# Relu in place in PSUM, one PSUM operand per vector subtraction, and every sixth group turned on the tensor engine

## Chip, cores and metric

One NeuronCore of a Trainium2 chip runs the whole kernel. The metric is the device time of one execution in microseconds; the profile adds the span from the first to the last instruction of one profiled execution. "Faster" or "slower" below means a lower or higher device time than that of the kernel before.

## What is computed

A graph layer with a residual and a layer norm, in float32: 100,000 nodes of 256 features, 25,000 edges sorted by `dst`.

```python
def mlp(h):
    return jax.nn.relu(h @ w1 + b1) @ w2 + b2
row, col = (edge_index[0], edge_index[1])      # src, dst
msgs = mlp(x[col])
agg = jax.ops.segment_sum(msgs, row, num_segments=x.shape[0])
out = mlp(x + agg)
x = _layernorm(x + out, axis=-1)
```

The kernel uses that most nodes have no edge: for such a node `mlp(x + agg)` is `mlp(x)`, which is also its message.

## The kernel before

Rows go in groups of 512 (128 partitions by J = 4). There are three stages.

**Sorting** (about the first 100 us): the vector engine (DVE) sorts the edges by `src`. The change doesn't touch it.

**Node stage** (NG = 196 groups, about 100 to 1375 us). For each group `x` is loaded twice by SyncE's queue: as it is (`xs`) and turned, features on partitions, from a copy that the host has turned (`xtt`, from the input `xt`). A float32 product is made of three float32r products, so each operand is split in a high part (rounded to float32r) and a low part (the difference). One step of the loop does, for neighbouring groups:
- TensorE (PE): `layer1` of group g into `node_hid_ps[g % 2]` (12 matmuls of 512 columns, L298), then `layer2` of group g-1 into the one `out_ps` (28 matmuls of 256 columns, L305 and L307).
- ScalarE (ACT): copies `out_ps` to `ms` (L402, the message), two Relus from PSUM to `hid` (L408), between them `xth`, the high part of a later group (L393), then two of the four normalisations of `ys` (L416) and a square root (L422).
- GpSimd (POOL): the other two normalisations (L253), an indirect DMA that gathers `x` rows of edge sources (L243), `hh`, the high part of `hid` (L262), and an indirect DMA that looks up `dst` (L236).
- DVE: `hl` = `hid` - `hh` (L600), `ys` = `ms` + `xs` (L608), reciprocal and shift of the layer norm (L589, L591), the row statistics (L580, L584), and `xtl`, the low part of the next group (L622).

**Edge stage** (EG = 49 groups, about 1375 us to the end). POOL issues, for each group, four indirect DMAs that gather messages (`md`, L288) and four that scatter finished rows of an older group (L279); it scatters group i-7 (BEHIND = 7) ahead of gathering group i. PE turns `md` into `xt_ps` and the source rows `xs` into `hid2_ps` (L314), DVE scans the messages along the sorted edges (L656), adds `x` (L663, `x2`), splits (L669), and PE and ACT run the two layers; hh is ACT's here (L454), `hl` is DVE's (L640), `ys` = `out_ps` + `xs` (L634).

Each engine's order is written out by hand; semaphores named after what is done (`n_hh`, `e_y`) tie them. Three of these waits matter here: PE's layer 2 of group m waits for `n_hl` of m and, before it overwrites `out_ps`, for `n_msg` of m-1; POOL's `hh` waits for both Relus; DVE's `hl` waits for `hh`.

Of the kernel before, what the change touches and what calls it, by code (L numbers as in the profile page):

```python
# [13 lines left out]
ROWS = J * P  # L14


def gnn_kernel(nc, x, xt, src, dst, w1, w2, b1, b2, out):
# [23 lines left out]
    with ExitStack() as ctx:  # L41
# [44 lines left out]
        hid = sb("hid", [P, 2, KD, ROWS])  # L86
# [10 lines left out]
        agg, x2 = xtt[:, 0:2], xtt[:, 2:4]  # L97
# [21 lines left out]
        n_high, n_low, n_layer1, n_relu, n_hh, n_hl, n_layer2, n_msg = (  # L119
            sem(n) for n in ("n_high", "n_low", "n_layer1", "n_relu", "n_hh", "n_hl", "n_layer2", "n_msg"))  # L120
# [99 lines left out]
        def _(pool):  # L220
# [27 lines left out]
            for g in range(NG + 3):  # L248
                m = g - 3
                if m >= 0:  # L250
                    pool.wait_ge(n_shift, m + 1)
                    for j in range(2, J):
# [3 lines left out]
                if g < ET:  # L256
                    fetch_source(g)
# [60 lines left out]
        def _(pe):  # L318
# [24 lines left out]
            for g in range(NG + 1):  # L343
                if g < NG:
# [12 lines left out]
            pe.wait_ge(n_relu, KD * NG)  # L357
# [358 lines left out]
```

## Time and profile before

| | us |
|---|---|
| device time, median of 3 runs (1940.36 to 1947.16) | 1944.53 |
| device time of the profiled execution | 1952.93 |
| its span, first to last instruction | 1951.1 |
| PE busy in the span | 1702.9 (87%) |
| DVE busy | 1596.8 (82%) |
| POOL busy | 1496.5 (77%) |
| ACT busy | 1161.9 (60%) |

Busy time counts an instruction from its start to its end. Matmuls overlap in the pipeline, so the start of one to the start of the next says what one costs. An instruction that is held up by something other than a semaphore, as by another engine's access, shows as a longer instruction, not as idle time. Busy shares are means over three unlike stages, so each stage is read for itself.

### The profile page before, as it was taken

What the parts mean: (1) busy time and instruction counts of PE and PEld (TensorE: products, weight loads), DVE (VectorE), ACT (ScalarE), POOL (GpSimd) and SP (SyncE); (2) the same over time, 40 slices, a digit from 0 to 9 for tenths busy, and PEclk for the clock granted to TensorE, in tenths of its full rate; (3) what the DMA queues carried; (4) which work ended last, traced back from release to release, by engine and by line L of the source; (5) the groups of instructions that cost most, each with busy time, mean ns of one, the idle gap of its engine ahead of it and who ended that gap; (6) DMA issues with size and microseconds to landing.
All of it is one profiled execution on the core that took longest, in us unless ns stands there. A gap on an engine that the chain in (4) does not pass through costs nothing. (4 is left out here: it accounts for less than half of the span.)

```text
span 1951.1 us, 32019 instructions
## 1 busy us (share of the span) xinstructions
PE 1702.9 (87%) x10618; PEld 1512.0 (77%) x10618; DVE 1596.8 (82%) x3690; ACT 1161.9 (60%) x1815; POOL 1496.5 (77%) x1387
## 2 busy tenths in 40 slices
PE   0199999999999999999999999999587877878875
PEld 0078888888888888888888888888477777777764
DVE  7878888888888888888888888888598788788784
ACT  0057676676767676767676667666355455544543
POOL 0068888888888888888888888888767777777775
PEclk9999999999999999999999999999899999989997
DMA  2079999999999999999999999997745455455531
GB/s 102 0 275 371 363 369 370 366 369 367 367 366 369 362 368 367 358 360 368 366 365 365 363 366 367 369 367 287 267 146 165 152 164 164 152 161 165 159 107 65
DMA packets 169533, 551.84 MB, mean 283 GB/s; under 512 B 31002, under 2 KB 31338, under 8 KB 169368
## 3 DMA queue, kind: packets, MB, share of 16 engines
q1 hardware_dynamic: 134872, 475.46, 67.1%
q0 software_dynamic: 34496, 74.32, 11.4%
q8 instruction: 85, 1.39, 0.3%
q14 instruction: 80, 0.66, 0.1%
HBM read 295.93 MB, written 256.64 MB: 283 GB/s over the span
## 5 line engine op out<-in xcount | busy, mean ns | idle before, releaser
L307 PE MATMUL out_ps<-w2h,hl 128*128 128x256 f32 x1960 | 558.0, 285 | 0.0
L307 PE MATMUL out_ps<-w2l,hh 128*128 128x256 f32 x1960 | 553.8, 283 | 0.0
L307 PE MATMUL out_ps<-w2h,hh 128*128 128x256 f32 x1960 | 551.6, 281 | 0.0
L298 PE MATMUL hid_ps<-xth,w1h 128*128 128x512 f32 x980 | 417.5, 426 | 16.9 <-DVE xtl L622 8.1
L408 ACT ACTIVATE hid<-hid_ps,b1c 128x512 f32<-128x512 f32 x392 | 270.5, 690 | 231.2 <-PE hid_ps L298 231.2
L236 POOL DMA_INDIRECT dst_idx<-in_dst_dram,edge_idx x196 | 379.6, 1937 | 31.1 <-issue 31.1
L600 DVE TENSOR_TENSOR hl<-hid,hh 128x1024 fp32r<-128x1024 f32 x196 | 240.1, 1225 | 187.5 <-POOL hh L262 187.5
L298 PE MATMUL hid_ps<-xth,w1l 128*128 128x512 f32 x980 | 391.7, 400 | 0.0
L298 PE MATMUL hid_ps<-xtl,w1h 128*128 128x512 f32 x980 | 391.1, 399 | 0.0
L307 PEld LDWEIGHTS out_ps<-w2h,hh 128*128 128x128 f32 x1960 | 369.2, 188 | 10.7
L307 PEld LDWEIGHTS out_ps<-w2l,hh 128*128 128x128 f32 x1960 | 370.6, 189 | 0.0
L307 PEld LDWEIGHTS out_ps<-w2h,hl 128*128 128x128 f32 x1960 | 370.1, 189 | 0.0
L580 DVE BATCH_NORM_STATS2 stats<-ys 128x6 f32<-128x256 f32 x980 | 344.0, 413 | 0.3 <-issue 0.3
L253 POOL TENSOR_SCALAR ys<-ys,rstd,shift 128x256 f32<-128x256 f32 x392 | 214.3, 554 | 142.6 <-DVE shift L591 142.6
L402 ACT COPY ms<-out_ps 128x1024 f32<-128x1024 f32 x196 | 199.3, 1017 | 165.6 <-PE out_ps L307 165.6
L243 POOL DMA_INDIRECT xg<-in_x_dram,read_idx x196 | 195.7, 999 | 127.1 <-DVE edge_idx L561 96.1
L262 POOL CAST hh<-hid 128x1024 fp32r<-128x1024 f32 x196 | 277.7, 1417 | 8.7 <-ACT hid L408 8.5
L305 PE MATMUL out_ps<-b2parts,ones 128*128 128x256 f32 x980 | 274.4, 280 | 4.8 <-DVE hl L640 2.4
L279 POOL DMA_INDIRECT out_dram<-ys,out_idx x196 | 218.0, 1112 | 78.6 <-issue 50.2
L298 PEld LDWEIGHTS hid_ps<-xth,w1h 128*128 128x128 f32 x980 | 189.1, 193 | 88.7 <-DVE xtl L622 53.1
L288 POOL DMA_INDIRECT md<-messages,dst_idx x196 | 208.9, 1066 | 59.6 <-issue 55.1
L608 DVE TENSOR_TENSOR ys<-ms,xs 128x1024 f32<-128x1024 f32 x196 | 238.9, 1219 | 2.2 <-ACT ms L402 2.2
(90 smaller groups left out, 2442.1 us busy)
## 6 DMA issues: line engine op xcount, KB each, us to landing
xtt<-in_xt_dram SPq DMA_DIRECT2D x196, 512.0 KB
messages<-ms SPq DMA_DIRECT2D x196, 512.0 KB, 6.5
xs<-in_x_dram SPq DMA_DIRECT2D x195, 512.0 KB, 5.7
out_dram<-ys SPq DMA_DIRECT2D x195, 512.0 KB
sources<-xg SPq DMA_DIRECT2D x49, 512.0 KB, 8.4
xs<-sources SPq DMA_DIRECT2D x49, 512.0 KB, 3.7
same<-same_row SPq DMA_DIRECT2D x49, 256.0 KB, 3.7
xg<-in_x_dram,read_idx POOLq DMA_INDIRECT x196
```

The lines of the kernel that those rows point to most:

```text
L236: pool.indirect_dma_start(dst_idx[:, t:t + 1], None, dst, bass.IndirectOffsetOnAxis(ap=edge_idx[:, t:t + 1], axis=0)).then_inc(p_dst, 16)
L253: last = pool.tensor_scalar(ys[:, m % NY, j, :], ys[:, m % NY, j, :], rstd[:, m % 3, j:j + 1], shift[:, m % 3, j:j + 1], ALU.mult, ALU.add)
L262: pool.tensor_copy(hh[:, g % 2, :, :], hid[:, g % 2, :, :]).then_inc(n_hh, 1)
L279: pool.indirect_dma_start(out, bass.IndirectOffsetOnAxis(ap=out_idx[:, t:t + 1], axis=0), ys[:, n, j, :], None, bounds_check=N - 1, oob_is ...
L288: pool.indirect_dma_start(md[:, n, j, :], None, messages, bass.IndirectOffsetOnAxis(ap=dst_idx[:, t:t + 1], axis=0)).then_inc(e_md[n], 16)
L298: done = nc.tensor.matmul(to[:, m, :], w[:, k, m * P:(m + 1) * P], v[:, n, k, :], start=(at == 0), stop=(at == len(parts) - 1))
L305: nc.tensor.matmul(out_ps[:, j, :], ones[:], b2parts[:], start=True, stop=False)
L307: done = nc.tensor.matmul(out_ps[:, j, :], v[:, n, k, j * P:(j + 1) * P], w[:, k, :], start=False, stop=(at == len(parts) - 1))
L408: nc.scalar.activation(hid[:, g % 2, m, :], node_hid_ps[g % 2][:, m, :], ACT.Relu, bias=b1c[:, m:m + 1]).then_inc(n_relu, 1)
L580: last = dve.bn_stats(stats[:, m % 2, j, :], ys[:, m % NY, j, :])
L600: dve.tensor_tensor(hl[:, k % 2, :, :], hid[:, k % 2, :, :], hh[:, k % 2, :, :].bitcast(F32), ALU.subtract).then_inc(n_hl, 1)
L608: dve.tensor_tensor(ys[:, m % NY, :, :], ms[:, m % NV, :, :], xs[:, m % NX, :, :], ALU.add).then_inc(n_y, 1)
```

## The change

- Relu writes back into the PSUM tile it reads; the tile `hid` is gone.
- In the node stage `hh` is made by ACT out of PSUM instead of by POOL out of SBUF. POOL does three of the four normalisations and ACT one (AJ = 1). POOL's gather stands first in its loop.
- DVE's `hl` reads PSUM and `hh`; `ys` of the node stage reads `out_ps` instead of `ms`, still after ACT's copy of it (`n_msg`), and PE's layer 2 now waits for that `ys` (`n_y`) instead of for the copy. `xtl` is moved ahead of the row statistics.
- Every sixth group (32 of 196) has no host-turned copy: PE turns it from `xs` into `xt_ps` with 8 transposes ahead of a layer 1, and ACT and DVE split it from there.
- In the edge stage `x2` is written in place in `hid2_ps` and split from there; PE runs layer 1 ahead of the transposes; DVE and ACT are put in another order.

The core of the diff:

```diff
@@ sync: load_node @@
-                if s >= NT:
-                    sp.wait_ge(n_low, s - NT + 1)
-                sp.dma_start(xtt[:, s % NT, :, :], xt[s]).then_inc(n_xt[s % NT], 16)
+                if from_host(s):
+                    c = copy_of(s)
+                    if c >= NT:
+                        sp.wait_ge(n_low, group_of(c - NT) + 1)
+                    sp.dma_start(xtt[:, c % NT, :, :], xt[c]).then_inc(n_xt[c % NT], 16)
@@ gpsimd, node loop @@
+                if g < ET:
+                    fetch_source(g)
                 m = g - 3
                 if m >= 0:
                     pool.wait_ge(n_shift, m + 1)
-                    for j in range(2, J):
+                    for j in range(AJ, J):
...
-                if g < NG:
-                    pool.wait_ge(n_relu, KD * (g + 1))
-                    if g >= 2:
-                        pool.wait_ge(n_layer2, g - 1)
-                    pool.tensor_copy(hh[:, g % 2, :, :], hid[:, g % 2, :, :]).then_inc(n_hh, 1)
@@ tensor, node loop @@
+                t = g + 2
+                if 0 <= t < NG and not from_host(t):
+                    pe.wait_ge(n_x[t % NX], 16 * (t // NX + 1))
+                    if t >= TURN:
+                        pe.wait_ge(n_low, t - TURN + 1)
+                    transposes(xt_ps, xs, t % NX).then_inc(n_turned, 1)
...
-                        pe.wait_ge(n_relu, KD * (g - 1))
+                        pe.wait_ge(n_hl, g - 1)
...
-                        pe.wait_ge(n_msg, m)
+                        pe.wait_ge(n_y, m)
                     layer2(m % 2).then_inc(n_layer2, 1)
@@ tensor, edge loop: layer1 moved ahead of the transposes @@
-                        pe.wait_ge(e_x2, t)
+                        pe.wait_ge(e_low, t)
                     transposes(hid2_ps, xs, t % NX).then_inc(e_turned_x, 1)
@@ scalar, node loop @@
-                        act.wait_ge(n_y, m - NV + 1)
...
-                        nc.scalar.activation(hid[:, g % 2, m, :], node_hid_ps[g % 2][:, m, :], ACT.Relu,
+                        nc.scalar.activation(node_hid_ps[g % 2][:, m, :], node_hid_ps[g % 2][:, m, :], ACT.Relu,
...
+                if 0 <= g < NG:
+                    act.wait_ge(n_relu, KD * (g + 1))
+                    if g >= 2:
+                        act.wait_ge(n_layer2, g - 1)
+                    nc.scalar.copy(hh[:, g % 2, :, :], node_hid_ps[g % 2][:]).then_inc(n_hh, 1)
...
-                    for j in range(2):
+                    for j in range(AJ):
@@ vector, node loop @@
-                    dve.tensor_tensor(hl[:, k % 2, :, :], hid[:, k % 2, :, :], hh[:, k % 2, :, :].bitcast(F32),
+                    dve.tensor_tensor(hl[:, k % 2, :, :], node_hid_ps[k % 2][:], hh[:, k % 2, :, :].bitcast(F32),
...
-                    dve.tensor_tensor(ys[:, m % NY, :, :], ms[:, m % NV, :, :], xs[:, m % NX, :, :],
-                                      ALU.add).then_inc(n_y, 1)
+                    dve.tensor_tensor(ys[:, m % NY, :, :], out_ps[:], xs[:, m % NX, :, :], ALU.add).then_inc(n_y, 1)
@@ vector, edge loop @@
+                    dve.tensor_tensor(xtl[:, k % 2, :, :], hid2_ps[:], xth[:, k % 3, :, :].bitcast(F32),
+                                      ALU.subtract).then_inc(e_low, 1)
...
+                    dve.tensor_tensor(hl[:, i % 2, :, :], hid_ps[:], hh[:, i % 2, :, :].bitcast(F32),
+                                      ALU.subtract).then_inc(e_hl, 1)
...
-                    dve.tensor_tensor(x2[:, t % 2, :, :], hid2_ps[:], agg[:, t % 2, :, :], ALU.add).then_inc(e_x2, 1)
+                    dve.tensor_tensor(hid2_ps[:], hid2_ps[:], agg[:, t % 2, :, :], ALU.add).then_inc(e_x2, 1)
```

On ACT, one step in the middle of the node stage, before the change:

```order
L402 COPY ms<-out_ps 128x1024
L408 ACTIVATE hid<-hid_ps,b1c 128x512
L393 CAST xth<-xtt 128x1024
L408 ACTIVATE hid<-hid_ps,b1c 128x512
L416 ACTIVATE ys<-ys,shift,rstd 128x256 x2
L422 ACTIVATE std<-mv,eps 128x4
```

The same step after the change:

```order
L423 COPY ms<-out_ps 128x1024
L427 ACTIVATE hid_ps<-hid_ps,b1c 128x512
L415 CAST xth<-xtt 128x1024
L427 ACTIVATE hid_ps<-hid_ps,b1c 128x512
L435 CAST hh<-hid_ps 128x1024
L440 ACTIVATE ys<-ys,shift,rstd 128x256
L446 ACTIVATE std<-mv,eps 128x4
```

The cast that makes `hh` has come in behind the second Relu, and one normalisation has gone.

On DVE, one step in the middle of the node stage, before the change:

```order
L600 TENSOR_TENSOR hl<-hid,hh 128x1024
L608 TENSOR_TENSOR ys<-ms,xs 128x1024
L589 RECIPROCAL rstd<-std 128x4
L591 SCALAR_TENSOR_TENSOR shift<-mv,rstd 128x4
L580 BN_STATS stats<-ys 128x6 x4
L584 BN_AGGR mv<-stats 128x2 x4
L622 TENSOR_TENSOR xtl<-xtt,xth 128x1024
```

The same step after the change:

```order
L620 TENSOR_TENSOR hl<-hid_ps,hh 128x1024
L628 TENSOR_TENSOR ys<-out_ps,xs 128x1024
L609 RECIPROCAL rstd<-std 128x4
L611 SCALAR_TENSOR_TENSOR shift<-mv,rstd 128x4
L637 TENSOR_TENSOR xtl<-xtt,xth 128x1024
L600 BN_STATS stats<-ys 128x6 x4
L604 BN_AGGR mv<-stats 128x2 x4
```

`xtl` now follows `shift` directly, and the first two subtractions and additions read one operand in PSUM; `xtl` still reads two in SBUF, except in a turned group.

On DVE, one step in the middle of the edge stage, before the change:

```order
L634 TENSOR_TENSOR ys<-out_ps,xs 128x1024
L640 TENSOR_TENSOR hl<-hid,hh 128x1024
L589 RECIPROCAL rstd<-std 128x4
L591 SCALAR_TENSOR_TENSOR shift<-mv,rstd 128x4
L580 BN_STATS stats<-ys 128x6 x4
L584 BN_AGGR mv<-stats 128x2 x4
L656 SCALAR_TENSOR_TENSOR xtt<-same,xtt,xt_ps 128x512 x2
L663 TENSOR_TENSOR xtt<-hid2_ps,xtt 128x1024
L669 TENSOR_TENSOR xtl<-xtt,xth 128x1024
```

The same step after the change:

```order
L654 TENSOR_TENSOR ys<-out_ps,xs 128x1024
L660 TENSOR_TENSOR xtl<-hid2_ps,xth 128x1024
L609 RECIPROCAL rstd<-std 128x4
L611 SCALAR_TENSOR_TENSOR shift<-mv,rstd 128x4
L674 SCALAR_TENSOR_TENSOR xtt<-same,xtt,xt_ps 128x512 x2
L680 TENSOR_TENSOR hl<-hid_ps,hh 128x1024
L600 BN_STATS stats<-ys 128x6 x4
L604 BN_AGGR mv<-stats 128x2 x4
L687 TENSOR_TENSOR hid2_ps<-hid2_ps,xtt 128x1024
```

`xtl` has moved to second place, `hl` behind the scan and the addition of `x` to the end, and each now has one operand in PSUM (the tile `xtt` in these rows is `agg` and `x2`, which lie in it).

## Rows read from the trace of the kernel before

**Rows 1.** Busy time by stretch: us, PE, PEld, DVE, ACT, POOL, clock, DMA, GB/s.
```profile
110.00:1370.00 1260.00, 1242.45 (x7789) 1099.71 (x7788) 1063.94 (x2523) 874.43 (x1358) 1060.46 (x972) 1.00 0.98 360
1430.00:1910.00 480.00, 385.03 (x2402) 350.02 (x2401) 389.14 (x690) 243.11 (x388) 375.70 (x343) 0.91 0.49 154
```
**Rows 2.** The line of ACT's message copy: min/median/max ns, first and last start.
```profile
L402 ACT COPY ms<-out_ps x196: 1012/1016/1024, 114.2 to 1373.7; 128x1024 f32<-128x1024 f32 x196
```
**Rows 3.** Timeline of DVE, node stage: start, duration (us), engine, line, idle before.
```profile
792.31 1.23 DVE L600 TENSOR_TENSOR hl<-hid,hh 128x1024 fp32r<-128x1024 f32 x1 [0.93 <-POOL hh L262]
793.45 1.22 DVE L608 TENSOR_TENSOR ys<-ms,xs 128x1024 f32<-128x1024 f32 x1
...
794.79 0.16 DVE L591 SCALAR_TENSOR_TENSOR shift<-mv,rstd 128x4 f32<-128x4 f32 x1
794.90 1.40 DVE L580 BATCH_NORM_STATS2 stats<-ys 128x6 f32<-128x256 f32 x4
...
796.63 1.20 DVE L622 TENSOR_TENSOR xtl<-xtt,xth 128x1024 fp32r<-128x1024 f32 x1
798.76 1.23 DVE L600 TENSOR_TENSOR hl<-hid,hh 128x1024 fp32r<-128x1024 f32 x1 [0.93 <-POOL hh L262]
```
**Rows 4.** Timeline of POOL, the same step.
```profile
795.06 1.10 POOL L253 TENSOR_SCALAR ys<-ys,rstd,shift 128x256 f32<-128x256 f32 x2 [0.68 <-DVE shift L591]
796.30 0.98 POOL L243 DMA_INDIRECT xg<-in_x_dram,read_idx  x1
797.29 1.44 POOL L262 CAST hh<-hid 128x1024 fp32r<-128x1024 f32 x1
798.88 1.94 POOL L236 DMA_INDIRECT dst_idx<-in_dst_dram,edge_idx  x1 [0.16 <-issue]
```
**Rows 5.** Timeline of ACT, the same stretch.
```profile
792.07 1.02 ACT L402 COPY ms<-out_ps 128x1024 f32<-128x1024 f32 x1 [1.36 <-PE out_ps L307]
...
798.18 1.01 ACT L402 COPY ms<-out_ps 128x1024 f32<-128x1024 f32 x1 [1.14 <-PE out_ps L307]
799.58 0.69 ACT L408 ACTIVATE hid<-hid_ps,b1c 128x512 f32<-128x512 f32 x1 [0.38 <-PE hid_ps L298]
...
801.11 0.69 ACT L408 ACTIVATE hid<-hid_ps,b1c 128x512 f32<-128x512 f32 x1
...
804.33 1.01 ACT L402 COPY ms<-out_ps 128x1024 f32<-128x1024 f32 x1 [0.83 <-PE out_ps L307]
```
**Rows 6.** Timeline of PE: first matmul of a layer 1 and of the following layer 2.
```profile
797.99 0.39 PE L298 MATMUL hid_ps<-xth,w1h 128*128 128x512 f32 x1
...
800.78 0.28 PE L305 MATMUL out_ps<-b2parts,ones 128*128 128x256 f32 x1
```
**Rows 7.** Timeline of DVE, node stage: a longer low part of x.
```profile
731.24 2.44 DVE L622 TENSOR_TENSOR xtl<-xtt,xth 128x1024 fp32r<-128x1024 f32 x1
```
**Rows 8.** Timeline of POOL in the edge stage: two neighbouring gathers.
```profile
1514.26 0.99 POOL L288 DMA_INDIRECT md<-messages,dst_idx  x1 [0.30 <-issue]
1515.56 1.93 POOL L288 DMA_INDIRECT md<-messages,dst_idx  x1 [0.30 <-issue]
```
**Rows 9.** Timeline of DVE at the same place.
```profile
1515.44 1.21 DVE L669 TENSOR_TENSOR xtl<-xtt,xth 128x1024 fp32r<-128x1024 f32 x1
```
**Rows 10.** The lines of POOL's scatters and gathers: min/median/max ns, first and last start.
```profile
L279 POOL DMA_INDIRECT out_dram<-ys,out_idx x196: 982/1011/2068, 1428.1 to 1944.0; - x196
L288 POOL DMA_INDIRECT md<-messages,dst_idx x196: 942/962/1952, 1380.1 to 1898.0; - x196
```
**Rows 11.** The line of the edge stage's addition out of PSUM.
```profile
L634 DVE TENSOR_TENSOR ys<-out_ps,xs x49: 1218/1224/1225, 1413.7 to 1930.6; 128x1024 f32<-128x1024 f32 x49
```
**Rows 12.** Timeline of PE in the edge stage: two sets of 8 transposes, then layer 1.
```profile
1609.89 1.09 PE L314 MATMUL xt_ps<-ident,md 128*128 128x128 f32 x8 [2.88 <-DMA md<-messages,dst_idx]
1610.82 1.04 PE L314 MATMUL hid_ps<-ident,xs 128*128 128x128 f32 x8
1611.61 0.47 PE L298 MATMUL hid_ps<-xth,w1h 128*128 128x512 f32 x1
```

More of the change, by code:

```diff
@@ L145, in uses, with from_host, copy_of, group_of @@
             return len(range(slot, n, slots))
+        def from_host(g):
+            return g % TURN != TURN - 1
+        def copy_of(g):
+            return g - (g + 1) // TURN
+        def group_of(c):
+            return c + c // (TURN - 1)
+        def turned_here(g):
+            return (g + 1) // TURN
         @block.sync
@@ L353, in _ @@
                     if m >= 1:
[L354 removed]
+                        pe.wait_ge(n_y, m)
                     layer2(m % 2).then_inc(n_layer2, 1)
[L357 removed]
+            pe.wait_ge(n_hl, NG)
             pe.wait_ge(n_low, NG)
             for i in range(-2, EG + 1):
+                if 0 <= i < EG:
+                    pe.wait_ge(e_low, i + 1)
+                    if i >= 1:
+                        pe.wait_ge(e_hl, i)
+                    for m in range(KD):
+                        layer1(hid_ps, i % 3, i % 2, m).then_inc(e_layer1, 1)
                 t = i + 2
@@ L389, in round_x @@
             def round_x(t):
-                act.wait_ge(n_xt[t % NT], 16 * (t // NT + 1))
+                if from_host(t):
+                    act.wait_ge(n_xt[copy_of(t) % NT], 16 * (copy_of(t) // NT + 1))
+                else:
+                    act.wait_ge(n_turned, turned_here(t))
                 if t >= 3:
                     act.wait_ge(n_layer1, KD * (t - 2))
-                nc.scalar.copy(xth[:, t % 3, :, :], xtt[:, t % NT, :, :]).then_inc(n_high, 1)
+                columns = xtt[:, copy_of(t) % NT, :, :] if from_host(t) else xt_ps[:]
+                nc.scalar.copy(xth[:, t % 3, :, :], columns).then_inc(n_high, 1)
             for g in range(-2, NG + 3):
@@ L431, in _ @@
                         act.wait_ge(n_layer1, KD * NG)
-                    nc.scalar.copy(xth[:, k % 3, :, :], x2[:, k % 2, :, :]).then_inc(e_high, 1)
+                    nc.scalar.copy(xth[:, k % 3, :, :], hid2_ps[:]).then_inc(e_high, 1)
+                if 0 <= i < EG:
+                    for m in range(KD):
+                        act.wait_ge(e_layer1, KD * i + m + 1)
+                        nc.scalar.activation(hid_ps[:, m, :], hid_ps[:, m, :], ACT.Relu,
+                                             bias=b1c[:, m:m + 1]).then_inc(e_relu, 1)
+                    act.wait_ge(e_relu, KD * (i + 1))
+                    if i < 2:
+                        act.wait_ge(n_layer2, NG)
+                    else:
+                        act.wait_ge(e_layer2, i - 1)
+                    nc.scalar.copy(hh[:, i % 2, :, :], hid_ps[:]).then_inc(e_hh, 1)
                 m = i - 3
@@ L439, in _ @@
                     last.then_inc(e_norm, 1)
-                if 0 <= i < EG:
-                    for m in range(KD):
-                        act.wait_ge(e_layer1, KD * i + m + 1)
-                        if m == 0 and i < 2:
-                            act.wait_ge(n_hl, NG)
-                        elif m == 0:
-                            act.wait_ge(e_hl, i - 1)
-                        nc.scalar.activation(hid[:, i % 2, m, :], hid_ps[:, m, :], ACT.Relu,
-                                             bias=b1c[:, m:m + 1]).then_inc(e_relu, 1)
-                    act.wait_ge(e_relu, KD * (i + 1))
-                    if i < 2:
-                        act.wait_ge(n_layer2, NG)
-                    else:
-                        act.wait_ge(e_layer2, i - 1)
-                    nc.scalar.copy(hh[:, i % 2, :, :], hid[:, i % 2, :, :]).then_inc(e_hh, 1)
                 m = i - 2
@@ L697 @@
         "xt": _np.ascontiguousarray(
-            padded.reshape(groups, P, J, kd, P).transpose(0, 4, 3, 2, 1).reshape(groups, P, kd, rows)),
+            padded.reshape(groups, P, J, kd, P).transpose(0, 4, 3, 2, 1).reshape(groups, P, kd, rows)[
+                [g for g in range(groups) if g % TURN != TURN - 1]]),
         "src": listed(_np.asarray(inputs["src"]), n),
```

71 lines of the change are left out of this document (28 added, 43 removed).

## The prediction

> **What bounds the kernel now.** I read the busy time by stretch first, to part the stages; then the timelines of one step on each engine; then, for the edge stage, POOL alone.
>
> The two stages have different limits [rows 1]. In the node stage PE is busy nearly all the time, at full clock, but busy overlaps, so the distance of steps has to be read. ACT's message copies run from 114.2 to 1373.7 us [rows 2]: 195 distances in 1259.5 us, 6.459 us each. That isn't PE's own rate. In a stretch just after a longer step PE has work in store and runs with no wait: the copies that follow its layer 2 are 6.11 and 6.15 us apart [rows 5], 6.13 on average. In the same stretch DVE starts its `hl` every 6.45 us [rows 3]. So DVE is what is slow, and it isn't slow by its work: from `hl` at 792.31 to the end of `xtl` at 797.83 are 5.52 us, and then it waits 0.93 us for POOL's `hh` [rows 3]. POOL's `hh` starts at 797.29, while `xtl` runs, and ends at 798.73, 0.90 us after `xtl` [rows 4]; POOL was not late, it was held while DVE read. The loop is 5.52 + 0.93 = 6.45 us: DVE waits for a cast that DVE's own subtraction has held up. PE loses the rest, 0.33 us per step.
>
> In the edge stage POOL is the limit, without slack. From 1430 to 1910 us it is busy 375.70 us in 343 calls [rows 1]; the other 104.3 us are 0.304 us per call, the 0.30 us of issue that stands before each [rows 8]. Eight calls make a group: 42.9 groups, 11.2 us each. DVE has 389.14 / 42.9 = 9.07 us of work per group, PE 9.0. What stretches POOL is again DVE: a gather that starts 0.12 us after a subtraction L669 takes 1.93 us where its neighbour took 0.99 [rows 8, 9].
>
> **The change, part by part.**
>
> *`hh` to ACT, out of PSUM.* The 0.93 us wait goes, since ACT's read of PSUM isn't held by `xtl`. What comes next is ACT's own time. By its row the second Relu starts 3.12 us after layer 1 began (797.99 to 801.11) [rows 5, 6] and ends at 3.81; the cast of 1024 out of PSUM is priced like the copy of 1024 out of PSUM, 1.02 us [rows 2], so `hh` is there at about 4.9 us. DVE is then at the end of its statistics and `hl` has until the next layer 2, 8.9 us, to be done: 4 us for 1.23. The cast adds 1.0 us to ACT and a normalisation less takes some 0.5 off; ACT has waits of 1.14 and 0.38 us in this step [rows 5]. Cost on the path: nothing, while these waits cover it.
>
> *Relu in place.* No row shows ACT writing PSUM. The nearest is the present Relu, 0.69 us out of PSUM into SBUF [rows 5]; I take that. Upwards: the wait of 0.38 us ahead of the first Relu is for layer 1 and can't be used; of the other, 1.14 us, the cast less a normalisation take 0.52, so 0.6 us stay, 0.3 for each Relu. Downwards a faster Relu gains nothing, since ACT isn't the limit.
>
> *`ys` out of PSUM, and PE waiting for it.* This is the added wait. Behind PE's wait stand the 28 matmuls of layer 2, and behind them all later steps. The chain is: layer 2 ends, ACT copies, DVE adds, the next layer 2 may start. The copy runs 798.18 to 799.19; the addition, 1.22 us in SBUF [rows 3] and 1.224 us with one operand in PSUM [rows 11], would end at 800.4; PE wants to go on at 800.78 [rows 6]. About 0.3 us to spare with the steps between engines taken off. DVE is free for it, since `hl` is now done earlier. Nothing on the path, but it is the thinnest cover here.
>
> *Three normalisations on POOL.* The third adds 0.55 us (1.10 for two) and the cast of 1.44 goes [rows 4]: POOL has 1.65 + 0.98 + 1.94 and about 0.5 of issue, 5.1 us in a step of 6.1. But `xtl`, still with two operands in SBUF, now follows `shift` at once, and `shift` is what releases POOL. Today DVE's next instruction starts at 794.90, POOL's at 795.06 [rows 3, 4]: DVE is 0.16 us ahead, and POOL should be the one that is held, by about 1.1 us, to 6.2 us. That is below the mean step that comes out here (6.28), so it costs nothing.
>
> *Every sixth group turned.* PE gets 8 transposes in 32 of the steps; in the edge stage such a set takes 0.93 us to the next set and 0.79 us to the first matmul of layer 1 [rows 12]. I take 0.93: 32 x 0.93 = 29.8 us, all on PE's path, because nothing else of PE's is idle once its waits are gone. In return 32 of 196 loads of 512 KB go. The stage moves 360 GB/s with the DMA engines 98% busy [rows 1], that is 2.33 MB per step of 6.459 us; 0.086 MB less per step is 2.24 MB, which at today's 360 GB/s would take 6.22 us. PE's mean step, 6.13 + 29.8/196 = 6.28 us, is longer, so transfers stay hidden; without the turning they would have asked for 6.46 us. The turned group reads `xs` four steps earlier than now; that load is released by a `ys` eight groups older, so some 20 us stay for it.
>
> Node stage: 196 x 6.13 + 29.8 = 1231.3 us against 196 x 6.459 = 1266.0. **Minus 34.7 us.** Bounds: 6.11 and 0.79 give minus 43; the waits that PE has now kept in full give plus 30 (rival C).
>
> *Edge stage, one operand in PSUM.* L640 and L669 were the two subtractions with both operands in SBUF; both read PSUM now. The scans and L663 and L634, which already read PSUM, keep their time (1.224 us for L634 [rows 11]), so DVE stays at 9.07 us. POOL's calls fall to what they take when not held: medians 1.011 and 0.962 us, minima 0.982 and 0.942 [rows 10]. For 343 calls the mean of the medians gives 375.7 - 338.4 = 37 us, that of the minima 46 us. I take **minus 40 us**, all on the path, since POOL has no idle time there. POOL's group is then 8 x (0.98 + 0.304) = 10.3 us, still above DVE's 9.07, so POOL goes on setting the pace. If the 49 calls outside the stretch gain as much as by the minima, 6 us more.
>
> *Edge stage, the order.* `x2` is done last in DVE's step, ACT rounds it, and `xtl` is second in the next, behind a `ys` of 1.22 us that covers the rounding. DVE's writing of `x2` into PSUM has no row; nearest is the same addition into SBUF, about 1.22 us [rows 11]; there is 1.2 us of room per group before DVE sets the pace. Normalising comes behind Relu and `hh` on ACT, 2.4 us later (two of 0.69, one of 1.02); layer 1 comes earlier on PE, which gives that back, and POOL scatters a group only 7 after gathering it. Nothing.
>
> The sum: minus 34.7 and minus 40 are minus 75 us. The profiled execution took 1952.93 us, of which 1951.1 are the span; it would be 1878. It lies 8.4 us above the median of the runs, in no one stage that I can name, so I take the difference off the median: 1944.5 - 75 = 1870 us.
>
> **The rivals.**
>
> *A. POOL gets ahead of `xtl`, and DVE is held: slower.* That this happens is seen: at 731.24 an `xtl` took 2.44 us where it takes 1.20 [rows 7, 3]. In the new order three normalisations are released at the moment when `xtl` starts, with 0.16 us between them. If POOL wins each time and goes through all three, DVE's step is 5.52 + 1.65 = 7.17 us in 164 groups (7.06, PE's, in the 32 turned): 1402 us, plus 136; with the edge stage's minus 40, 2040 us. Held for one normalisation DVE needs 6.07 us and nothing is lost; for two, 6.62 us: 1950 us, no change. So it ends slower from about 1.1 us of holding per step. Against it: DVE's start comes first by the rows. 10%, of which 7% slower.
>
> *B. The calls of the edge stage stay long.* If POOL is held by something else that runs at the same time, the edge stage gives nothing: 1944.5 - 35 = 1910 us. Against it: the long call started inside a subtraction with two SBUF operands, and its neighbour did not [rows 8, 9]. The Trainium skill ("SBUF — State Buffer", section "Who interferes with whom") says that a DVE instruction with two SBUF inputs contends with a GpSimd instruction that reads SBUF, and infers that it doesn't hold up the making of DMA descriptors; by that inference the edge stage would gain nothing. The trace speaks against the inference (1.93 us against 0.99). 10%.
>
> *C. PE's waits stay, in another place.* The chain of copy and addition has 0.3 us to spare; if its end comes 0.6 us later than I reckon, PE waits 0.3 us per step as now and the transposes come on top: node stage plus 30, edge minus 40: 1935 us. 8%.
>
> *D. ACT becomes the limit.* If a Relu into PSUM took 1.18 us instead of 0.69, a step would be 2 x 0.49 less the 0.6 us of slack longer, 0.38 us, and the 75 us gone; at 1.5 us it is 1.0 us per step, 200 us: about 2070. The Trainium skill ("ScalarE: Activation LUTs", section "Step-by-step: what each stage is for") calls PSUM the lower-latency destination for ACT. No row here shows it. A doubling of one instruction's time by its target alone has no sign in any row: 3%.
>
> **How the numbers follow.** Forecast 1870 us, 69%; A 10%, B 10%, C 8%, D 3%. The lower end: node minus 43, edge minus 46 and 6 more, 1849 us. The upper end takes in B and C: 1935 us; A and D are left out. A measurement of this kernel can tell about 0.3% from no change. Faster by more: 69 + 10 + most of C, 86%; within: the mild form of A and some of C, 5%; slower: 9%.
>
> **What would show it.** In the profile after: no wait of DVE for `hh` of 0.93 us; message copies 6.1 us apart, 7.1 in turned steps; PE's first matmul of layer 2 without a wait for `ys` (C if there is one); `xtl` at 1.2 us and POOL's first normalisation lengthened instead (A if the other way round); POOL's scatters and gathers at 0.95 to 1.0 us in the mean, POOL still without idle time from the first scatter on (B if they keep 1.1); the Relu at 0.7 us or less (D). I am wrong if DVE's PSUM reads cost much more than 1.22 us, or if another load comes late because the transfers don't keep up.

## The result, and the profile after

The changed kernel takes 1883.12 us (median of 4 runs, 1882.78 to 1883.43) against 1945.85 us for the kernel before, run beside it (4 runs, 1940.36 to 1954.33). The ratio is 0.9674 with an interval of 0.9638 to 0.971: **faster by 3.3%**. The forecast was 1870 us, the range 1849 to 1935. Of the two profiled executions one took 1952.93 us (before) and the other 1883.04 us (after), a difference of 69.9 us where the forecast's sum was 75.

Busy time by stretch after, columns as in [rows 1]: us, PE, PEld, DVE, ACT, POOL, clock, DMA, GB/s.

```profile
110.00:1330.00 1220.00, 1220.00 (x8038) 1114.80 (x8039) 1055.62 (x2521) 967.86 (x1359) 831.69 (x964) 1.00 0.97 358
1400.00:1840.00 440.00, 363.43 (x2425) 325.19 (x2424) 386.45 (x698) 233.78 (x387) 335.26 (x343) 0.97 0.53 167
```

In the node stage PE now has no gap at all (1220.00 of 1220.00 us). In the edge stage POOL's 335.26 us and 343 gaps of 0.304 us are 439.5 of 440 us: it is still the limit there, with less to do than in [rows 1]. The lines of the operations that changed come next: min/median/max ns of one, first and last start.

```profile
L423 ACT COPY ms<-out_ps x196: 996/1015/1017, 113.5 to 1338.5; 128x1024 f32<-128x1024 f32 x196
L427 ACT ACTIVATE hid_ps<-hid_ps,b1c x392: 654/662/673, 105.3 to 1327.7; 128x512 f32<-128x512 f32 x196
L435 ACT CAST hh<-hid_ps x196: 1013/1016/1020, 107.5 to 1328.4; 128x1024 fp32r<-128x1024 f32 x196
L637 DVE TENSOR_TENSOR xtl<-xtt,xth x164: 1215/1224/1459, 101.0 to 1321.2; 128x1024 fp32r<-128x1024 f32 x164
L272 POOL TENSOR_SCALAR ys<-ys,rstd,shift x588: 544/551/1511, 122.3 to 1344.8; 128x256 f32<-128x256 f32 x196
L253 POOL DMA_INDIRECT dst_idx<-in_dst_dram,edge_idx x196: 944/983/992, 100.4 to 1329.3; - x196
L687 DVE TENSOR_TENSOR hid_ps<-hid_ps,xtt x49: 1204/1206/1233, 1360.6 to 1840.0; 128x1024 f32<-128x1024 f32 x49
```

The message copies run from 113.5 to 1338.5 us, 1225.0 / 195 = 6.282 us apart, against 6.459 [rows 2]. The last one starts 35.2 us earlier than before; from there to the end of the span are 542.4 us instead of 577.4, another 35.0 us. These two are the whole gain. One step on DVE, to be laid beside [rows 3] (start, duration, engine, line, idle before):

```profile
604.12 1.23 DVE L628 TENSOR_TENSOR ys<-out_ps,xs 128x1024 f32<-128x1024 f32 x1 [0.65 <-ACT ms L423]
605.47 0.16 DVE L611 SCALAR_TENSOR_TENSOR shift<-mv,rstd 128x4 f32<-128x4 f32 x1
605.54 1.22 DVE L637 TENSOR_TENSOR xtl<-xtt,xth 128x1024 fp32r<-128x1024 f32 x1
606.69 1.40 DVE L600 BATCH_NORM_STATS2 stats<-ys 128x6 f32<-128x256 f32 x4
608.41 1.19 DVE L620 TENSOR_TENSOR hl<-hid_ps,hh 128x1024 fp32r<-128x1024 f32 x1
610.26 1.23 DVE L628 TENSOR_TENSOR ys<-out_ps,xs 128x1024 f32<-128x1024 f32 x1 [0.65 <-ACT ms L423]
```

The wait of 0.93 us for `hh` is gone; `hl` starts without one. DVE waits 0.65 us for ACT's copy, which hangs on PE's layer 2: DVE follows PE now. The two additions are 6.14 us apart. The same step on POOL, and then on PE, the first matmul of a layer 1 and of the layer 2 behind it:

```profile
605.73 2.54 POOL L272 TENSOR_SCALAR ys<-ys,rstd,shift 128x256 f32<-128x256 f32 x3 [1.20 <-DVE shift L611]
608.43 0.98 POOL L253 DMA_INDIRECT dst_idx<-in_dst_dram,edge_idx  x1 [0.16 <-issue]
609.72 0.95 POOL L260 DMA_INDIRECT xg<-in_x_dram,read_idx  x1 [0.30 <-issue]
```

```profile
602.88 0.40 PE L310 MATMUL hid_ps<-xth,w1h 128*128 128x512 f32 x1
...
605.68 0.28 PE L317 MATMUL out_ps<-b2parts,ones 128*128 128x256 f32 x1
```

POOL's three normalisations take 2.54 us instead of 3 x 0.55, since `xtl` runs beside the first; `xtl` keeps its 1.22 us. The lookup of `dst` has come down from 1.94 us [rows 4] to 0.98. PE goes from layer 1 to layer 2 in 2.80 us, as before (2.79 [rows 6]): it doesn't wait for `ys`.

The edge stage, in the page's list of the costliest groups (count, busy us, mean ns, idle before), before:

```profile
L279 POOL DMA_INDIRECT out_dram<-ys,out_idx x196 | 218.0, 1112 | 78.6 <-issue 50.2
L288 POOL DMA_INDIRECT md<-messages,dst_idx x196 | 208.9, 1066 | 59.6 <-issue 55.1
```

and after:

```profile
L291 POOL DMA_INDIRECT out_dram<-ys,out_idx x196 | 195.6, 998 | 86.6 <-issue 59.7
L300 POOL DMA_INDIRECT md<-messages,dst_idx x196 | 187.7, 958 | 59.6 <-issue 57.7
```

The 392 calls went from 426.9 to 383.3 us, 43.6 less. But the idle time ahead of the scatters rose from 78.6 to 86.6 us. Of either, some 59 us (196 x 0.30) are the issue that stands before each call; what rose lies in one place, ahead of the first scatter. POOL's timeline there, before and after:

```profile
1428.14 1.02 POOL L279 DMA_INDIRECT out_dram<-ys,out_idx  x1 [11.30 <-ACT ys L437]
```

```profile
1379.25 0.95 POOL L300 DMA_INDIRECT md<-messages,dst_idx  x1 [0.30 <-issue]
...
1400.51 1.02 POOL L291 DMA_INDIRECT out_dram<-ys,out_idx  x1 [20.32 <-ACT ys L472]
```

POOL has gathered its seven groups and waits for the first finished group: 20.32 us instead of 11.30. That is 9.0 us more; the other waits ahead of scatters shrank by 1. So 43.6 us gained and 8.0 given back leave 35.6 us, against the 35.0 that the stage gained. Not all of the 9.0 us is a longer path. From the start of the last message copy (1373.7 us before, 1338.5 after) to the first scatter are 54.5 us before and 62.0 after, 7.5 more; for the rest POOL only comes to its wait sooner, since its 28 gathers ahead of it take 26.5 us in the sum instead of 28.6.

### The profile page after: what moved, and what is told of

Same layout as the page of the kernel before. It is cut to its first block, busy times and chain, and to the rows that moved or that the text cites. A ratio compares the mean times of both kernels' runs of the same rounds, so it can differ in the third digit from the quotient of the medians.

```text
span 1880.9 us, 32287 instructions
## 1 busy us (share of the span) xinstructions
PE 1661.9 (88%) x10874; PEld 1504.3 (80%) x10874; DVE 1586.6 (84%) x3690; ACT 1247.3 (66%) x1815; POOL 1229.7 (65%) x1387
## 4 chain that ended last, share of the span: by engine, by line
PE 68%; POOL 13%; issue 9%; DVE 7%; ACT 2%; DMA 1%; POOLq 0%; DVEq 0%
PE out_ps L319 30%; PE hid_ps L310 30%; POOL out_dram L291 7%; POOL md L300 6%; PE out_ps L317 5%; PE xt_ps L326 2%; DVE keys L495 2%; DVE keys L504 1%; DMA md<-messages,dst_idx 1%; DVE turned L495 1%; DVE xtt L674 1%; ACT ys L472 1%; DVE hid_ps L687 0%; DVE hl L680 0%; DVE stats L600 0%
## 5 line engine op out<-in xcount | busy, mean ns | idle before, releaser
L272 POOL TENSOR_SCALAR ys<-ys,rstd,shift 128x256 f32<-128x256 f32 x588 | 465.4, 800 | 311.3 <-DVE shift L611 311.3
L310 PE MATMUL hid_ps<-xth,w1h 128*128 128x512 f32 x980 | 391.1, 399 | 4.6 <-DVE hl L680 2.9
L427 ACT ACTIVATE hid_ps<-hid_ps,b1c 128x512 f32<-128x512 f32 x392 | 259.4, 662 | 195.2 <-PE hid_ps L310 195.2
L628 DVE TENSOR_TENSOR ys<-out_ps,xs 128x1024 f32<-128x1024 f32 x196 | 240.0, 1225 | 152.6 <-ACT ms L423 152.6
L260 POOL DMA_INDIRECT xg<-in_x_dram,read_idx x196 | 185.9, 949 | 155.4 <-DVE edge_idx L581 95.9
L291 POOL DMA_INDIRECT out_dram<-ys,out_idx x196 | 195.6, 998 | 86.6 <-issue 59.7
L620 DVE TENSOR_TENSOR hl<-hid_ps,hh 128x1024 fp32r<-128x1024 f32 x196 | 234.7, 1198 | 9.1 <-ACT hh L435 6.2
L300 POOL DMA_INDIRECT md<-messages,dst_idx x196 | 187.7, 958 | 59.6 <-issue 57.7
L310 PEld LDWEIGHTS hid_ps<-xtl,w1h 128*128 128x128 f32 x980 | 184.9, 189 | 44.0
L253 POOL DMA_INDIRECT dst_idx<-in_dst_dram,edge_idx x196 | 192.7, 983 | 31.4 <-issue 31.3
```

The costliest lines, as they stand in the source:

```text
L253: pool.indirect_dma_start(dst_idx[:, t:t + 1], None, dst, bass.IndirectOffsetOnAxis(ap=edge_idx[:, t:t + 1], axis=0)).then_inc(p_dst, 16)
L272: last = pool.tensor_scalar(ys[:, m % NY, j, :], ys[:, m % NY, j, :], rstd[:, m % 3, j:j + 1], shift[:, m % 3, j:j + 1], ALU.mult, ALU.add)
L291: pool.indirect_dma_start(out, bass.IndirectOffsetOnAxis(ap=out_idx[:, t:t + 1], axis=0), ys[:, n, j, :], None, bounds_check=N - 1, oob_is ...
L300: pool.indirect_dma_start(md[:, n, j, :], None, messages, bass.IndirectOffsetOnAxis(ap=dst_idx[:, t:t + 1], axis=0)).then_inc(e_md[n], 16)
L310: done = nc.tensor.matmul(to[:, m, :], w[:, k, m * P:(m + 1) * P], v[:, n, k, :], start=(at == 0), stop=(at == len(parts) - 1))
L427: nc.scalar.activation(node_hid_ps[g % 2][:, m, :], node_hid_ps[g % 2][:, m, :], ACT.Relu, bias=b1c[:, m:m + 1]).then_inc(n_relu, 1)
```

## The experiments

My theory after the result: (1) the node gain comes from taking `hh` off POOL, and the rest of the node edits bring nothing; the turning costs what it was priced at, and may not be needed; (2) the edge gain comes from PSUM operands, less a longer fill. The rivals: transfers would ask for more without the turning; the edge calls are shorter because of the new order; POOL and DVE contend the other way round. Each run is against the kernel before on the same chip.

| run | median us | ratio to before | interval |
|---|---|---|---|
| edge_sbuf | 1904.99 | 0.9747 | 0.9731 to 0.9763 |
| no_turn | 1855.87 | 0.9496 | 0.948 to 0.9511 |
| hh_pool | 1989.97 | 1.0184 | 1.0167 to 1.0201 |
| behind9 | 1868.55 | 0.9564 | 0.9548 to 0.958 |
| hh_act_only | 1888.93 | 0.9684 | 0.9641 to 0.9728 |
| late_copy2 | 1918.31 | 0.9837 | 0.9794 to 0.9879 |
| pool_first | 1875.75 | 0.9619 | 0.9578 to 0.9661 |
| best | 1841.88 | 0.9441 | 0.94 to 0.9482 |
| pool_first6 | 1877.06 | 0.9611 | 0.9585 to 0.9638 |
| best_copies | 1833.95 | 0.9388 | 0.9362 to 0.9413 |
| xtl_last | 1883.7 | 0.9642 | 0.9616 to 0.9668 |

The first four shared a before of 1953.48 us, the next four 1950.99, the last three 1952.18, each group on another chip. Where a run is set against the changed kernel below, its 1883.12 us above are meant, which weren't measured again on these chips.

### Without the turning

```diff
-TURN = 6
+TURN = 1 << 20
```

> The changed kernel with no group turned on PE: all 196 groups come turned from the host, as before the change. Theory 1 (PE alone sets the node stage's step and the transfers have room): the step is 6.13 us in all groups instead of 6.28 in the mean, 1883 - 30 = about 1853 us, at 379 GB/s. Theory 2 (the DMA engines, 97% busy at 358 GB/s, have no more than some 366 GB/s to give): 2.33 MB per step take 6.37 us or more, 1883 + 17 = 1900 us or slower, with waits for loads or stores on some engine.

Measured: 1855.87 us, 27.3 us faster than the changed kernel. The stretch and the line of the message copy:

```profile
110.00:1300.00 1190.00, 1190.00 (x7761) 1082.48 (x7759) 1050.14 (x2511) 970.54 (x1356) 862.16 (x960) 1.00 1.00 380
```

```profile
L423 ACT COPY ms<-out_ps x196: 995/1015/1015, 114.7 to 1312.1; 128x1024 f32<-128x1024 f32 x196
```

All 196 host copies are loaded and the step is 1197.4 / 195 = 6.14 us. The transfers moved 380 GB/s, where the forecast had taken 360 for a ceiling. PE has no gap in either kernel; the 32 turned groups cost (1225.0 - 1197.4) / 32 = 0.86 us each, and buy nothing. The Trainium skill ("HBM Reference", section "Specifications (TRN2)") says that a core that streams alone gets well above its 358 GB/s share of the memory, about 425; the 380 GB/s here agree.

### Only `hh` moved, in the kernel before

```diff
@@ gpsimd, node loop of the kernel before @@
-                    for j in range(2, J):
+                    for j in range(1, J):
...
-                if g < NG:
-                    pool.wait_ge(n_relu, KD * (g + 1))
-                    if g >= 2:
-                        pool.wait_ge(n_layer2, g - 1)
-                    pool.tensor_copy(hh[:, g % 2, :, :], hid[:, g % 2, :, :]).then_inc(n_hh, 1)
@@ scalar, node loop @@
+                if 0 <= g < NG:
+                    act.wait_ge(n_relu, KD * (g + 1))
+                    if g >= 2:
+                        act.wait_ge(n_layer2, g - 1)
+                    nc.scalar.copy(hh[:, g % 2, :, :], hid[:, g % 2, :, :]).then_inc(n_hh, 1)
...
-                    for j in range(2):
+                    for j in range(1):
```

> The kernel before with one edit, in the node stage alone: ACT makes hh, out of hid in SBUF, and one normalisation; POOL makes three normalisations and no hh. No turning, no operand in PSUM, the old order. Theory (the loop of POOL's held cast and DVE's wait is the whole gain of the node stage): the step falls from 6.46 to PE's 6.13 us, 196 x 0.33 = 65 us less than before, about 1945 - 65 = 1880 us, or a ratio of 0.967. Rival (Relu in place, ys out of PSUM or the earlier xtl are needed too): less than half of it, above 1910 us.

Measured: 1888.93 us (0.9684). Its message copies:

```profile
L397 ACT COPY ms<-out_ps x196: 994/1015/1020, 113.7 to 1310.4; 128x1024 f32<-128x1024 f32 x196
```

The last copy starts 63.3 us earlier than before, with Relu into SBUF and every DVE subtraction of the node stage still reading SBUF. This one edit, the cast to ACT and one normalisation to POOL in exchange, gives the step of 6.14 us; in the changed kernel the turning takes 28 us of that back. Relu in place and the PSUM operands bring the node stage nothing in time.

### `hh` back on POOL, in the changed kernel

```diff
-AJ = 1
+AJ = 2
@@ gpsimd, node loop: order as in the kernel before @@
+                    pool.tensor_copy(hh[:, g % 2, :, :], hid[:, g % 2, :, :]).then_inc(n_hh, 1)
@@ scalar: Relu writes hid, no cast @@
-                    nc.scalar.copy(hh[:, g % 2, :, :], node_hid_ps[g % 2][:]).then_inc(n_hh, 1)
@@ vector @@
-                    dve.tensor_tensor(hl[:, k % 2, :, :], node_hid_ps[k % 2][:], hh[:, k % 2, :, :].bitcast(F32),
+                    dve.tensor_tensor(hl[:, k % 2, :, :], hid[:, k % 2, :, :], hh[:, k % 2, :, :].bitcast(F32),
```

> The changed kernel, but in the node stage Relu writes SBUF, and POOL makes hh out of it and does two normalisations, with POOL's loop as before the change; turning, ys out of PSUM, DVE's order and the edge stage stay as changed. Theory (the loop in which POOL's cast is held by DVE's xtl and DVE then waits for it set the step): DVE waits for hh again, the step is about 6.45 us or, in turned groups, up to 7.1: 1883 + 33 to 55 = 1916 to 1938 us. Rival (the gain came from fewer loads, or from ys and its wait): 1883 us within 5.

Measured: 1989.97 us, 1.8% slower than the kernel before. One step on POOL and the wait of DVE:

```profile
601.39 2.02 POOL L271 TENSOR_SCALAR ys<-ys,rstd,shift 128x256 f32<-128x256 f32 x2 [0.67 <-DVE shift L612]
603.57 0.98 POOL L261 DMA_INDIRECT xg<-in_x_dram,read_idx  x1 [0.16 <-issue]
604.55 1.05 POOL L280 CAST hh<-hid 128x1024 fp32r<-128x1024 f32 x1
...
608.38 2.01 POOL L271 TENSOR_SCALAR ys<-ys,rstd,shift 128x256 f32<-128x256 f32 x2 [0.67 <-DVE shift L612]
```

```profile
605.64 1.23 DVE L621 TENSOR_TENSOR hl<-hid,hh 128x1024 fp32r<-128x1024 f32 x1 [1.47 <-POOL hh L280]
```

The direction was right, the size missed. The cast itself is quick now (1.05 us, not 1.44). What is held is the normalisation ahead of it, 2.02 us for two instead of 1.10, by the early `xtl`; and here it stands in the loop `shift`, normalisation, gather, cast, `hl`, `ys`, `shift`, which takes 6.99 us. So the early `xtl` only goes together with a POOL that nobody waits for.

### The edge stage with its operands in SBUF, in the new order

```diff
-        agg = xtt[:, 0:2]
+        agg, x2 = xtt[:, 0:2], xtt[:, 2:4]
...
-                    dve.tensor_tensor(xtl[:, k % 2, :, :], hid2_ps[:], xth[:, k % 3, :, :].bitcast(F32),
+                    dve.tensor_tensor(xtl[:, k % 2, :, :], x2[:, k % 2, :, :], xth[:, k % 3, :, :].bitcast(F32),
...
-                    dve.tensor_tensor(hl[:, i % 2, :, :], hid_ps[:], hh[:, i % 2, :, :].bitcast(F32),
+                    dve.tensor_tensor(hl[:, i % 2, :, :], hid[:, i % 2, :, :], hh[:, i % 2, :, :].bitcast(F32),
...
-                    dve.tensor_tensor(hid2_ps[:], hid2_ps[:], agg[:, t % 2, :, :], ALU.add).then_inc(e_x2, 1)
+                    dve.tensor_tensor(x2[:, t % 2, :, :], hid2_ps[:], agg[:, t % 2, :, :], ALU.add).then_inc(e_x2, 1)
```

(ACT's Relu and its two casts there follow suit.)

> The changed kernel, but in the edge stage Relu writes an SBUF tile and x2 lies in SBUF again, so that both subtractions of DVE read two SBUF operands; the new order of the engines stays. Theory (a subtraction with two SBUF operands holds up POOL's indirect DMAs): POOL's scatters and gathers go from 0.98 us back to about 1.09 us in the mean, a group from 10.3 to 11.2 us, the node stage stays: 1883 + 40 = about 1923 us. Rival (it was the new order of PE, DVE and ACT that shortened the edge stage): the calls stay at 0.98 us, 1883 us within 5.

Measured: 1904.99 us, 22 us slower than the changed kernel, about midway between theory (1923) and rival (1883). The two groups of calls and the first scatter:

```profile
L301 POOL DMA_INDIRECT md<-messages,dst_idx x196 | 211.6, 1080 | 59.6 <-issue 57.7 <-ACT ys L473 1.2 <-PE xt_ps L327 0.6
L292 POOL DMA_INDIRECT out_dram<-ys,out_idx x196 | 199.9, 1020 | 81.0 <-issue 60.0 <-ACT ys L473 20.7 <-DMA out_dram<-ys,out_idx 0.3
1401.49 1.02 POOL L292 DMA_INDIRECT out_dram<-ys,out_idx  x1 [16.14 <-ACT ys L473]
```

Together 411.5 us: between 426.9 (before) and 383.3 (after). So the order alone takes 15.4 us off the calls, and the operands, in the new order, another 28.2.

The traces show how the two go together. In the kernel before, 92 of the 392 calls start while a subtraction with two SBUF operands runs. 69 of them take more than 1.2 us, and all 69 start in its first 0.9 us; the 300 calls that start elsewhere take 1.02 us at most. The 92 take 1.448 us in the mean against 0.979 of the others, 43 us more in all: nearly the whole of the 43.6 us. In the changed kernel 86 calls start in the first 0.9 us of one of these subtractions, now with an operand in PSUM, and none takes more than 1.02 us. In the present run as many calls as before start beside a subtraction (90), but only 39 in its first 0.9 us instead of 74, and 36 are long instead of 69. So both gains have one cause, the two SBUF operands; the new order only moves calls out of their way. PSUM operands in the old order weren't run; an estimate from this count is that they would have brought the 43 us by themselves.

From the start of the last message copy (1339.9 us) to the first scatter are 61.6 us here, against 54.5 before (54.0 in hh_act_only, which has the old order too) and 62.0 in the changed kernel. So the longer path is the order's: 7.1 us, and 0.4 for the operands. The further rise of the wait from 16.14 to 20.32 us comes from POOL's 28 gathers, which take 30.3 us here and 26.5 in the changed kernel.

The Trainium skill ("SBUF — State Buffer", section "Who interferes with whom") says that a DVE instruction with at most one SBUF input, outside its two-port modes, doesn't contend with GpSimd; the 86 calls agree. It infers that two SBUF inputs leave the making of descriptors alone. The calls as a whole are held here, but each also reads its row numbers (`dst_idx`, `out_idx`) from SBUF, and no run parts the two.

### The fill: scatter nine groups behind

```diff
-        BEHIND = 7
+        BEHIND = 9
```

> The changed kernel with BEHIND = 9 instead of 7: POOL gathers two more groups before its first scatter. Theory (the 20.3 us in which POOL waits for the first normalised group are lost time, since POOL has no slack after it): two gathers of 5.0 us each move into that wait, minus 10 us, and the waits of 5.0, 1.3 and 1.4 us near the end go too: 1866 to 1873 us. Rival (the wait is only moved: DVE now waits for scatters before it may write ys again, or the chain after the last gather sets the end): 1883 us or more.

Measured: 1868.55 us, 14.6 us faster. POOL ahead of its first scatter:

```profile
1386.15 0.94 POOL L300 DMA_INDIRECT md<-messages,dst_idx  x1 [2.59 <-PE xt_ps L326]
...
1398.48 1.03 POOL L291 DMA_INDIRECT out_dram<-ys,out_idx  x1 [7.63 <-ACT ys L472]
```

It waits 2.59 + 7.63 = 10.2 us instead of 20.3, and spends the time between on gathers that it would have to make anyway. The first scatter comes no sooner (61.7 us after the last message copy, 62.0 in the changed kernel): the path of the first group is as long as it was, but half of the wait is now filled with work. Over the whole stage the idle time ahead of gathers and scatters is 61.8 + 69.7 = 131.5 us instead of 59.6 + 86.6 = 146.2: 14.7 us less, which is the whole gain.

### How thin the cover of layer 2 is

```diff
                     act.wait_ge(n_layer2, m + 1)
+                    for a in range(2):
+                        nc.scalar.activation(spare[:, m, a:a + 1], onesf[:, 0:1], ACT.Sqrt, bias=eps[:, 0:1])
```

> The changed kernel with two small Sqrt instructions of ACT (128x1, not used) ahead of each message copy in the node stage, so that the copy, and behind it ys and PE's next layer 2, come some 0.4 to 0.6 us later. Theory (the cover of that chain is about 0.3 us, and what goes beyond it is waited for by PE): PE waits 0.1 to 0.3 us for ys in the 164 steps without transposes, 16 to 50 us more than 1883: 1900 to 1933 us; no wait in turned steps. Rival (the cover is thicker, for PE has matmuls in store): within 5 us of 1883.

Measured: 1918.31 us, 35 us slower. ACT in one step, and PE from layer 1 to layer 2:

```profile
605.23 0.48 ACT L423 ACTIVATE spare<-onesf,eps 128x1 f32<-128x1 f32 x2 [0.23 <-PE out_ps L320]
605.62 0.99 ACT L426 COPY ms<-out_ps 128x1024 f32<-128x1024 f32 x1
```

```profile
605.03 0.39 PE L311 MATMUL hid_ps<-xth,w1h 128*128 128x512 f32 x1
...
608.01 0.36 PE L318 MATMUL out_ps<-b2parts,ones 128*128 128x256 f32 x1
```

The copy starts 0.39 us later than it could; layer 2 follows layer 1 by 2.98 us instead of 2.80. So 0.2 us of the delay are covered and the rest is paid in every step that isn't turned: the last copy starts at 1374.2 instead of 1338.5 us, 35.7 / 164 = 0.22 us each.

### POOL ahead of `xtl`

Two small copies, whose result nobody reads, ahead of `xtl`, and then six:

```diff
                 if j < NG:
+                    for a in range(2):
+                        dve.tensor_copy(spare[:, j, a:a + 1], onesf[:, 0:1])
                     dve.wait_ge(n_high, j + 1)
```

> The changed kernel with two small copies of DVE (128x1, not used) between shift and xtl in the node stage, so that POOL's normalisations start ahead of xtl. Theory (whichever of the two reads SBUF first holds the other for one whole instruction): xtl takes up to 0.55 us longer and POOL's first normalisation 0.55 instead of 1.47 us; DVE's step is 5.5 + 0.4 + 0.55 = 6.45 us, above PE's 6.13: about 1883 + 40 us. Rival 1 (POOL goes through all three before DVE gets in): xtl 2.8 us, step 7.5 us, 1883 + 200 us or more. Rival 2 (DVE isn't held): xtl stays at 1.22 us, step 6.13 us, 1883 us within 5.

> The changed kernel with six small copies of DVE (128x1, not used) between shift and xtl; with two of them xtl still started 0.05 us ahead of POOL's normalisations. Six put it some 0.3 us behind. Theory (whichever starts first holds the other for one instruction): POOL's first normalisation takes 0.55 us instead of 1.5, xtl 1.2 + 0.3 to 0.5 us; DVE's step is about 6.4 us against PE's 6.13: 1883 + 30 to 50 us. Rival 1 (POOL goes through all three before DVE gets in): xtl 2.6 us, step 7.4 us, 1883 + 200 us. Rival 2 (DVE is never held by a normalisation): xtl 1.22 us, step about 6.13 us, 1883 us within 8.

Measured: 1875.75 and 1877.06 us. With two copies the race isn't turned round: `xtl` starts 0.05 us ahead of POOL and POOL is held. With six POOL's record starts first:

```profile
603.55 1.21 DVE L640 TENSOR_TENSOR xtl<-xtt,xth 128x1024 fp32r<-128x1024 f32 x1
```

```profile
603.37 2.74 POOL L273 TENSOR_SCALAR ys<-ys,rstd,shift 128x256 f32<-128x256 f32 x3 [0.96 <-DVE shift L612]
```

POOL is still the one that is held (2.74 us for three, where 1.65 is free) and `xtl` keeps its 1.21: starting 0.18 us ahead isn't enough to hold DVE. So DVE isn't held, as rival 2 of both runs had it. What neither theory nor rivals expected is that both are faster than the changed kernel, by 7.4 and 6.1 us, and in the node stage: the last message copies start at 1330.6 and 1330.9 us instead of 1338.5. In a step without turning, layer 2's 28 matmuls took 3.30 us instead of 3.33 (starts in PE's timeline), and the steps were 6.09 us apart instead of 6.13. On one chip the four executions of pool_first6 took 1875.03 to 1878.63 us and those of xtl_last (below) 1883.27 to 1883.98, so the difference is no matter of chips. Why more work on DVE makes PE quicker isn't settled; that `xtl` comes later isn't enough, since in xtl_last it comes later still.

### `xtl` back behind the statistics

```diff
+                if 0 <= m < NG:
+                    if m >= 3:
+                        dve.wait_ge(n_norm_a, m - 2)
+                        dve.wait_ge(n_norm_p, m - 2)
+                    row_stats(m, n_y, n_stats, n_mv)
                 j = g + 1
...
-                if 0 <= m < NG:
-                    if m >= 3:
-                        dve.wait_ge(n_norm_a, m - 2)
-                        dve.wait_ge(n_norm_p, m - 2)
-                    row_stats(m, n_y, n_stats, n_mv)
```

> The changed kernel with xtl put back behind the row statistics in the node stage, as before the change. Theory (PE sets the step and everything on DVE and POOL is covered): POOL's first normalisation falls from 1.47 to 0.55 us, and the time stays: 1883 us within 5. Rival (xtl's early place is needed, since PE waits for it, or xtl now holds another of POOL's calls and the step grows): 1890 us or more, with PE waiting for xtl.

Measured: 1883.7 us, no change. Yet no normalisation is held any more:

```profile
L272 POOL TENSOR_SCALAR ys<-ys,rstd,shift x588: 545/552/561, 122.7 to 1345.4; 128x256 f32<-128x256 f32 x196
L253 POOL DMA_INDIRECT dst_idx<-in_dst_dram,edge_idx x196: 944/1847/2022, 100.6 to 1329.9; - x196
```

The longest normalisation is 561 ns instead of 1511. The hold has moved: the `dst` lookup, which now starts beside `xtl`, takes 1847 ns instead of 983. Wherever it falls, it costs nothing while POOL isn't waited for, and the early `xtl` brings nothing.

### The best version

Without the turning and with BEHIND = 9 (best), and the same with the two small copies (best_copies):

```diff
-TURN = 6
+TURN = 1 << 20
...
-        BEHIND = 7
+        BEHIND = 9
```

> The changed kernel without turning and with BEHIND = 9, the two edits that made it faster each by itself (by 27 and 15 us). They are in different stages, so they add up: 1883 - 27 - 15 = about 1841 us. Rival (without turning the node stage ends with a queue of stores, which eats part of the fill that BEHIND = 9 saves): 1846 to 1856 us.

> The fastest version so far (no turning, BEHIND = 9, 1841.9 us) with the two small DVE copies between shift and xtl that took 7 us off the changed kernel. Theory (the copies move DVE's and ACT's accesses against PE's matmuls, and layer 2's 28 matmuls then take 3.30 instead of 3.33 us, whatever the rest does): 196 x 0.04 = 7 us less, about 1834 us. Rival (the copies changed something about the turned steps only): 1842 us within 3.

Measured: 1841.88 us, which is what the two gains give when they add up (1883.1 - 27.3 - 14.6 = 1841.2), and 1833.95 us, the fastest of all: 0.9388 of the kernel before, 0.9362 to 0.9413. The copies give 7.9 us here too, so their effect isn't an accident of one kernel. The node stage of best_copies:

```profile
110.00:1300.00 1190.00, 1187.28 (x7797) 1081.15 (x7797) 1078.63 (x2917) 975.11 (x1361) 884.71 (x967) 1.00 1.00 381
```

## Why the prediction was right or wrong

**`hh` to ACT**: right. The wait of DVE is gone, the cast takes 1.016 us as priced, and hh_act_only shows that this edit alone carries the node stage.

**Relu in place**: right that it costs nothing; it took 0.662 us where 0.69 was assumed. Rival D is out.

**`ys` out of PSUM, and PE waiting for it**: right that PE doesn't wait. The cover is 0.2 us rather than 0.3. Rival C didn't happen, though late_copy2 shows that 0.4 us would have brought most of it.

**Three normalisations on POOL**: right that POOL is the one held (by 0.9 us where 1.1 was taken), and that it costs nothing (xtl_last). Rival A didn't come. The argument for that, that DVE starts first by the rows, isn't what decides: pool_first6 let POOL start first and DVE wasn't held.

**Every sixth group turned**: the time was right, the reason wrong. The step was forecast at 6.28 us and is 6.282; each turned group costs 0.86 us where 0.93 was taken. But "without the turning they would have asked for 6.46 us" failed. It took a rate observed while DVE and PE set the pace, 360 GB/s, for the most that the transfers could do; no_turn and hh_act_only load everything in 6.14 us per step. The DMA engines' 98% [rows 1] misled: the share was 0.97 to 1.00 at 358 and at 380 GB/s alike.

**Edge stage, one operand in PSUM**: the sum was nearly right (43.6 us of calls against 40, or up to 52 with the calls outside the stretch), and so was the cause: every long call of the kernel before starts inside a subtraction with two SBUF operands, and none is left. The pace is still POOL's, as said. Rival B is out: the prediction set one long call against the inference that it rests on, and the kernel before has 69.

**Edge stage, the order**: "Nothing" failed. The order lengthens the path to the first scatter by 7.1 us. It also saves 15.4 us of calls as long as the operands lie in SBUF (edge_sbuf); with an operand in PSUM, by the count there, nothing is left for it to save. The step looked at the steady pace, where later normalising is indeed hidden, and not at the first group, for which nothing hides it: there POOL waits for the whole path of one group.

**The sum and the level**: 69.9 us between the profiled executions against 75: of the 5 us, 4 are what POOL waits longer ahead of its scatters (8.0) less what the calls (3.6) and the node stage (0.5) gave above the forecast; the last 1 isn't placed. The other 8 of the 13 us by which 1870 is short come from "so I take the difference off the median": before's three runs shown had a median of 1944.53, but beside the experiments it was 1951 to 1953.5 us. Taken off the profiled 1952.93 the forecast had been 1878.

## What to carry to other kernels

Where an engine waits for a cast that its own reads hold up, moving the cast to an engine that isn't held can give the whole gain of the stage, as it did here; measure that alone before adding edits that pay for a limit nobody has reached yet. A rate that a stage happens to run at isn't the ceiling of its transfers, not even at 98% busy: take the pacing engine's limit away and look whether the rate rises. And where a stage fills a pipeline, price a longer path for its first group apart from the steady pace.

## What the runs showed of the hardware that was not expected

- The busy share of the DMA engines says little of what is left: 0.97 at 358 GB/s, 1.00 at 380 and at 381.
- Indirect DMAs on POOL are lengthened by DVE instructions with two SBUF operands: the `dst` lookup 1.94 to 0.98 us once it no longer falls beside one, the 392 calls of the edge stage 43 us in all. Only a call that starts after the subtraction is held: of 64 calls that were under way when one began, none took more than 1.02 us.
- POOL is the one held even when its record starts 0.18 us before DVE's, though in the kernel before DVE's `xtl` took 1.7 us or more in four steps (one of them [rows 7]). In three of these DVE's record even starts first, 0.3 to 0.6 us ahead of POOL's cast, and `xtl` ends 1.09 us behind that cast each time. What decides is open.
- Two unread copies of 128x1 per step on DVE save 7.4 and 7.9 us in two kernels, by a slightly quicker layer 2 on PE (3.30 against 3.33 us). The cause is open.
